# Gate logits from one float32 copy, a shorter choice of experts and a new order of work in a post-norm block on eight cores

### What is the reference?

```python
x = layernorm(x + causal_linear_attention(x) @ W_o)              # no weights in this norm
q_in = rope(x); q, k = q_in @ Wq.T + bq, q_in @ Wk.T + bk; v = x @ Wv.T + bv
attn = softmax(where(causal, q @ k.T / sqrt(8), -inf))           # 16 heads of 8
x1 = layernorm(x + (attn @ v) @ out_proj_w.T + out_proj_b) * ln1_w + ln1_b
gates = softmax(x1 @ gate_w.T + gate_b)                          # 8 experts
top_idx = top_k(gates, 2); top_gates = take_along_axis(gates, top_idx)
moe = sum(take(x1 @ expert_w.T + expert_b, top_idx) * top_gates) # all 8 experts are computed
x = layernorm(x + layernorm(x1 + moe) * ln2_w + ln2_b)           # the last norm has no weights
```

### What does the change do?

ScalarE copies the turned x1 out of the bank once, in float32, into the two buffers that the rotary stage used; the gate logits read this copy in one product per tile. GpSimd now makes the high and low parts for the experts from the copy, in two operations, and the experts wait for them. The expert numbers are compared as unsigned integers, without a cast. For the last sequence the exponentials are scaled by the reciprocal sum ahead of the marks, and experts 2 and 3 (counted from 0; of eight) are scaled by ScalarE and added by GpSimd; a `total` joins them with VectorE's six. The load of the expert biases is issued ahead of the first row-maxima transfers. The lists of all engines are in a new order; the diff shows the core and part of the lists.

```diff
         x1 = [tokens(f"x1_{i}") for i in range(2)]
+        x1T = [r[:, :, :].rearrange("p t d -> p (t d)") for r in (rot_c, rot_t)]
...
                 last.then_inc(c4_ready.sem, 1)
 
             def logits(b):
-                pe.wait_ge(x1_lo_ready.sem, x1_lo_ready.at(b))
-                for t in range(NT):
-                    for part in range(2):
-                        last = mm(chain_bank(b)[:, t * E:(t + 1) * E],
-                                  x1_hl[b % 2][:, part, t * P:(t + 1) * P].bitcast(F32), cut["w_gate"],
-                                  start=part == 0, stop=part == 1)
+                pe.wait_ge(x1T_ready.sem, x1T_ready.at(b))
+                for t in range(NT):
+                    last = mm(chain_bank(b)[:, t * E:(t + 1) * E], x1T[b % 2][:, t * P:(t + 1) * P], cut["w_gate"],
+                              start=True, stop=True)
                 last.then_inc(gl_ready.sem, 1)
 
             def experts(b, ep):
...
                     pe.wait_ge(w_lo_set.sem, w_lo_set.at(0))
                     pe.wait_ge(bias_lo_set.sem, bias_lo_set.at(0))
 
+                if ep == 0:
+                    pe.wait_ge(x1_lo_ready.sem, x1_lo_ready.at(b))
                 last_b, last_ep = expert_bank_user(b, ep)
                 if last_b is not None and (last_b == LAST or last_ep % 2 == 0):
                     for t in range(NT):
...
             lin_output(0)
-            first_warm(9)
-            lin_scores(1)
-            inputs(0)
             value_bias_turned()
             lin_keys(1)
+            lin_scores(1)
+            value_bias_out()
+            first_warm(9)
+            inputs(0)
             first_warm(2)
             queries_keys(0)
             lin_values(1)
             lin_output(1)
             values(0)
-            value_bias_out()
             inputs(1)
             queries_keys(1)
             first_warm(5)
...
-            def x1_high(b):
+            def x1_copy(b):
                 act.wait_ge(c4_ready.sem, c4_ready.at(b))
+                act.wait_ge(rot_ready.sem, rot_ready.at(NB - 1))
                 if b >= 2:
-                    act.wait_ge(ex_ready.sem, ex_ready.at(b - 2))
-                run(x1_hl[b % 2][:, 0, :], chain_bank(b)[:, 0:T], ACT.Copy).then_inc(x1_hi_ready.sem, 1)
+                    act.wait_ge(gl_ready.sem, gl_ready.at(b - 2))
+                    act.wait_ge(x1_lo_ready.sem, x1_lo_ready.at(b - 2))
+                run(x1T[b % 2][:, :], chain_bank(b)[:, 0:T], ACT.Copy).then_inc(x1T_ready.sem, 1)
 
...
-            def x1_low(b):
-                dve.wait_ge(x1_hi_ready.sem, x1_hi_ready.at(b))
-                if b >= 2:
-                    dve.wait_ge(ex_ready.sem, ex_ready.at(b - 2))
-                vec.tensor_tensor(x1_hl[b % 2][:, 1, :], chain_bank(b)[:, 0:T], x1_hl[b % 2][:, 0, :].bitcast(F32),
-                                  ALU.subtract).then_inc(x1_lo_ready.sem, 1)
...
+                if b > 0:
+                    dve.wait_ge(hit_ready.sem, hit_ready.at(b - 1))
                 for t in range(NT):
                     last = vec.max_index(topi[:, t, :], top[:, t, :], lg[:, t, :])
                 last.then_inc(topi_ready.sem, 1)
 
-            def places_float(b):
+            def hits(b):
                 dve.wait_ge(topi_ready.sem, topi_ready.at(b))
-                vec.tensor_copy(topf[:, :, :], topi[:, :, :]).then_inc(topf_ready.sem, 1)
-
-            def hits(b):
-                dve.wait_ge(topf_ready.sem, topf_ready.at(b))
                 if b > 0:
                     dve.wait_ge(sel_ready.sem, sel_ready.at(b - 1))
                 for r in range(2):
                     last = vec.tensor_tensor(hit[:, r, :, :], cut["iota"].unsqueeze(1).to_broadcast([P, NT, E]),
-                                             topf[:, :, r:r + 1].to_broadcast([P, NT, E]), ALU.is_equal)
+                                             topi[:, :, r:r + 1].to_broadcast([P, NT, E]), ALU.is_equal)
...
-                first = ep * (2 if b == LAST else 1)
+                first = (0, None, 2, 4)[ep] if b == LAST else ep
...
             def total(b):
 
                 for t in range(NT):
-                    dve.wait_ge(acc_ready[t].sem, acc_ready[t].at(b))
+                    dve.wait_ge(acc_ready[t].sem, acc_ready[t].at(b, 6 if b == LAST else 4))
                 dve.wait_ge(gated_sum_ready.sem, gated_sum_ready.at(b))
                 vec.tensor_tensor(acc[:, :, 0, :], acc[:, :, 1, :], gated[:, 0, :, :],
                                   ALU.add).then_inc(moe_ready.sem, 1)
...
+            def last_shares():
+                dve.wait_ge(ge_ready.sem, ge_ready.at(LAST))
+                dve.wait_ge(ginv_ready.sem, ginv_ready.at(LAST))
+                dve.wait_ge(gate_ready.sem, gate_ready.at(LAST - 1))
+                vec.tensor_tensor(gsel[:, :, :], ge[:, :, :], ginv[:, :].unsqueeze(2).to_broadcast([P, NT, E]),
+                                  ALU.mult).then_inc(gsel_ready.sem, 1)
+
+            def last_gates():
+                dve.wait_ge(gsel_ready.sem, gsel_ready.at(LAST))
                 dve.wait_ge(sel_ready.sem, sel_ready.at(LAST))
-                dve.wait_ge(ge_ready.sem, ge_ready.at(LAST))
-                dve.wait_ge(gate_ready.sem, gate_ready.at(LAST - 1))
-                vec.tensor_tensor(gsel[:, :, :], ge[:, :, :], sel[:, :, :], ALU.mult).then_inc(gsel_ready.sem, 1)
+                dve.wait_ge(gated_ready.sem, gated_ready.at(LAST - 1))
+                vec.tensor_tensor(gate[:, :, :], gsel[:, :, :], sel[:, :, :], ALU.mult).then_inc(gate_ready.sem, 1)
 
...
             constants()
             feature_map(0)
-            lin_mask(0)
             key_sums(0)
             denominator_terms(0)
+            lin_mask(0)
             feature_map(1)
             denominators(0)
+            key_sums(1)
+            denominator_terms(1)
             lin_residual(0)
             statistics0(0)
             moments0(0)
-            key_sums(1)
-            denominator_terms(1)
             norm0(0)
             rotary(0)
             lin_mask(1)
             lin_residual(1)
+            output_bias()
...
-            gate_sum(3)
             last_selected()
-            shift3(1)
-            gates(3)
+            last_shares()
+            last_gates()
             combine(3, 0)
-            combine(3, 1)
             combine(3, 2)
             combine(3, 3)
             statistics3(2)
+            total(3)
+            moments3(2)
             statistics2(3)
...
+            def x1_parts(b):
+                pool.wait_ge(x1T_ready.sem, x1T_ready.at(b))
+                if b >= 2:
+                    pool.wait_ge(ex_ready.sem, ex_ready.at(b - 2))
+                gp.tensor_copy(x1_hl[b % 2][:, 0, :], x1T[b % 2][:, :]).then_inc(x1_hi_ready.sem, 1)
+                pool.wait_ge(x1_hi_ready.sem, x1_hi_ready.at(b))
+                gp.tensor_tensor(x1_hl[b % 2][:, 1, :], x1T[b % 2][:, :], x1_hl[b % 2][:, 0, :].bitcast(F32),
+                                 ALU.subtract).then_inc(x1_lo_ready.sem, 1)
+
             def gated_sum(b, n):
 
                 pool.wait_ge(gated_ready.sem, gated_ready.at(b, n + 1))
                 gp.tensor_tensor(gated[:, 2 * n, :, :], gated[:, 2 * n, :, :], gated[:, 2 * n + 1, :, :],
-                                 ALU.add).then_inc(pair_ready.sem, 1)
+                                 ALU.add).then_inc((gated_sum_ready if b == LAST else pair_ready).sem, 1)
...
             causal(1, 3)
+            selected(0)
+            x1_parts(0)
             causal(2, 0)
+            causal(2, 1)
             with_biases(2)
-            expert_low()
-            causal(2, 1)
-            selected(0)
+            with_biases(3)
+            first_affine(1)
             causal(2, 2)
             causal(2, 3)
-            first_affine(1)
             gated_sum(0, 0)
+            gated_sum(0, 1)
             causal(3, 0)
-            gated_sum(0, 1)
-            with_biases(3)
+            x1_parts(1)
             selected(1)
             causal(3, 1)
             second_affine(0)
+            causal(3, 2)
             first_affine(2)
+            causal(3, 3)
             gated_sum(1, 0)
-            causal(3, 2)
-            causal(3, 3)
             gated_sum(1, 1)
+            x1_parts(2)
             selected(2)
             second_affine(1)
             gated_sum(2, 0)
             gated_sum(2, 1)
+            x1_parts(3)
             second_affine(2)
+            gated_sum(3, 0)
```

More of the change, by code:

```diff
@@ L783, in _ @@
             b_unit(0, 2, 2)
+            a_unit(1, 2, 2)
+            maxima_turned(1, 0)
+            weighted(0, 1)
             b_unit(0, 3, 0)
-            maxima_turned(1, 0)
-            a_unit(1, 2, 2)
-            weighted(0, 1)
             a_unit(1, 3, 0)
@@ L795, in _ @@
             a_unit(2, 0, 0)
-            a_unit(2, 0, 1)
             b_unit(1, 0, 0)
             b_unit(1, 0, 1)
+            a_unit(2, 0, 1)
             weighted(0, 3)
-            a_unit(2, 0, 2)
-            inputs(3)
             b_unit(1, 0, 2)
```

(238 more changed lines are left out.)

34 lines of the change are left out of this document (14 added, 20 removed).

### What did one profiled run look like?

The page is one execution under the profiler, slowest core; times in us unless marked ns, Lnnn a source line. Parts: engine busy times, 40 slices in busy tenths (PEclk is TensorE's granted clock), DMA queues, the critical chain, the costliest instruction groups (busy, mean ns, idle before and its releaser), DMA issues.

```text
span 139.8 us, 3445 instructions; the slowest of 8 cores (137.2 to 139.8 us)
## 1 busy us (share of the span) xinstructions
PE 110.5 (79%) x943; PEld 90.3 (65%) x953; DVE 98.7 (71%) x317; ACT 71.0 (51%) x181; POOL 69.2 (49%) x79
## 2 busy tenths in 40 slices
PE   0197948966989999999999999999987895987000
PEld 0064627644868887798787968989767794667000
DVE  3924687454999568558985696884876686887981
ACT  4043514342115876967575636567769757436050
POOL 7999100601995688333261964363858934233000
PEclk9999995999999999999999999999999999999655
DMA  1997100053500033000510000000000010000102
GB/s 38 272 270 250 46 0 7 8 142 93 178 34 4 9 92 142 2 7 13 165 57 0 12 0 0 5 7 2 2 5 0 0 42 5 0 0 0 40 0 77
DMA packets 5940, 7.08 MB, mean 51 GB/s; under 512 B 417, under 2 KB 4769, under 8 KB 5922
## 3 DMA queue, kind: packets, MB, share of 16 engines
q1 hardware_dynamic: 5778, 6.77, 16.0%
q10 hardware_dynamic: 144, 0.10, 0.5%
HBM read 3.07 MB, written 0.52 MB: 26 GB/s over the span
## 4 chain that ended last, share of the span: by engine, by line
PE 50%; DVE 22%; issue 12%; DMA 8%; ACT 4%; DVEq 1%; POOL 1%; SPq 0%; ACTq 0%; POOLq 0%
PE bank L634 5%; PE bank L591 5%; PE bank L655 5%; PE bank L596 5%; DMA qk_st<-hl 4%; PE bank L639 4%; DMA pack<-params 4%; DVE mx L1363 3%; PE bank L477 3%; PE bank L724 3%; DVE x_in L1474 2%; PE bank L558 2%; DVE st L1280 2%; PE bank L599 2%; PE bank L696 2%
## 5 line engine op out<-in xcount | busy, mean ns | idle before, releaser
L1363 DVE TENSOR_REDUCE mx<-bank 128x2 f32<-128x512 f32 (+1 forms) x48 | 30.5, 680 | 4.9 <-PE bank L591 2.6
L1008 ACT ACTIVATE shared<-bank 128x512 f32<-128x512 f32 x48 | 27.1, 596 | 13.4 <-PE bank L639 5.8
L1778 POOL TENSOR_SCALAR_AFFINE_SELECT shared<-shared 128x1024 f32<-128x1024 f32 x16 | 17.4, 1092 | 16.5 <-ACT shared L1008 16.5
L724 PE MATMUL bank<-w_hl,x_hl 128*128 128x256 f32 x96 | 15.6, 280 | 0.0
L596 PE MATMUL bank<-qk_st 126*128 126x256 f32 x64 | 13.8, 310 | 0.3 <-DVE mx L1363 0.3
L634 PE MATMUL bank<-qk_st 128*128 128x256 f32 x64 | 13.6, 312 | 0.0
L724 PEld LDWEIGHTS bank<-w_hl,x_hl 128*128 128x128 f32 x96 | 13.6, 188 | 0.0
L1065 ACT ACTIVATE ve<-mv,eps_tile 128x2 f32<-128x2 f32 x16 | 4.7, 295 | 14.6 <-DVE mv L1286 14.6
L591 PE MATMUL bank<-qk_st 126*128 126x128 f32 x64 | 12.0, 309 | 0.0
L655 PE MATMUL bank<-shared,v_aug 128*32 128x256 f32 x128 | 10.6, 390 | 0.7 <-POOL shared L1778 0.7
L1760 POOL MEMSET qk_st<- 128x4096 f32 x3 | 10.5, 3512 | 0.4 <-POOLq L1966 0.4
(11 more groups left out here) (144 smaller groups left out, 254.1 us busy)
## 6 DMA issues: line engine op xcount, KB each, us to landing
qk_st<-hl SPq DMA_DIRECT2D x12, 256.0 KB
pack<-params SPq DMA_DIRECT2D x1, 780.0 KB, 11.8
pack<-params SPq DMA_DIRECT2D x1, 705.0 KB, 10.9
shared<-xt SPq DMA_DIRECT2D x2, 256.0 KB, 5.1
x_in<-x SPq DMA_DIRECT2D x2, 256.0 KB, 7.7
out<-u_lin SPq DMA_DIRECT2D x4, 128.0 KB, 1.9
pack<-params SPq DMA_DIRECT2D x1, 385.0 KB, 7.2
qk_st<-m_hl SPq DMA_DIRECT2D x16, 8.0 KB
```

The source lines that it names most:

```text
L724: last = mm(dst, x1_hl[b % 2][:, part, t * P:(t + 1) * P], w_hl[:, w_part, cols], start=False, stop=(part, w_part) == (0, 1))
L1008: run(dst, src, ACT.Exp, scale=SCALE).then_inc(b_used.sem, 1)
L1363: vec.tensor_reduce(dst, query_bank(b, slot)[:, :].rearrange("p (g x) -> p g x", g=heads), AX.X, ALU.max).then_inc(a_used.sem, 1)
L1778: gp.affine_select(out=blocks, in_=blocks, compare_op=ALU.is_ge, fill=0.0, base=0, pattern=[[0, 2 * G], [1, P]], channel_multiplier=-1).th ...
```

### What were the times without the change?

| | before |
|---|---|
| median of 3 runs, us | 142.03 (141.19 to 142.09) |
| the profiled execution's own time, us | 141.38 |
| its span on the slowest core, us | 139.8 (cores 137.2 to 139.8) |
| busy share PE, PEld, DVE, ACT, POOL | 79, 65, 71, 51, 49% |
| chain that ended last, by engine | PE 50%, DVE 22%, issue 12%, DMA 8%, ACT 4% |

### What did the forecast say?

The prediction took TensorE as full in the middle and, from 100 us on, the last batch's chain through VectorE as setting the end: 142.0 - 1.6 - 0.5 - 0.4 = 139.5 us, range 137.0 to 142.2.

### Faster or slower?

| | before | after |
|---|---|---|
| median, us | 142.06 (141.19 to 142.39, 6 runs) | 138.46 (137.53 to 139.88, 6 runs) |
| profiled execution: time, span of the slowest core | 141.38, 139.8 | 138.30, 136.7 |
| busy share PE, PEld, DVE, ACT, POOL | 79, 65, 71, 51, 49% | 79, 64, 70, 53, 54% |

A forecast was written before the change was run, and what follows sets the result against it.

The forecast's parts named there:

- 1.6 gained: Last sequence's chain at the end: its products and total end near 130.7 instead of 132.28 us.
- 0.5 in the full middle: Middle, where TensorE is full: one more saved set of gate logits gives 0.5 us.
- 0.4 at the start: Key sums of the second pair, moved off the way of the first norm: perhaps 0.4 of their 0.66 us.
- gates 1.9 us earlier: Last sequence: shorter x1 handoff, fewer logit products, no cast, one product less; gates at about 126.1 instead of 128.0.
- experts 0.6 later: Last sequence: the split on GpSimd, behind the gated sums, ends at about 125.1, so experts start 0.6 us later.
- The handoff of x1: Last sequence: with one copy, logits start some 0.15 us after ScalarE's copy ends, 0.65 saved.
- Four products off VectorE for one total: Last sequence's sums: four of sixteen products leave VectorE, 1.04 us, and one total of 0.43 comes.
- The rival of masks held back by the four splits on GpSimd: Splits up to 1.4 us each delay two masks TensorE needs; with tail gain eaten, 144 us; slower 0.14.

### Why the time came as forecast and the account did not

The forecast was 139.5 us from 142.0, made of 1.6 gained in the tail (from the last turning of x1, its transposing on TensorE, to the end), 0.5 in the full middle and 0.4 at the start. Measured is 138.46 from 142.06, and the terms came out otherwise: 2.8 in the middle, 0.3 lost in the tail, nothing to be seen at the start. That they too add up to 2.5 is luck.

**The main cause: the middle, 2.8 us.** From the first score unit to the last turning of x1 the kernel before took 88.1 us on every core, the kernel after 85.3 on seven of eight. The order accounts for half: with all old operations in the new order this stretch is 86.7 on the cores whose clock stayed at 1.00. The rest needs the lighter work in that order, and the logit products are most of it: done twice in the kernel after, with all else as it is, the stretch grows by 1.2 us, to 86.5. TensorE is nearly full there (busy for 83.3 of the 88.1 us before and 81.4 of the 85.3 after), so what it does not do counts. The prediction priced one set of logits at 0.5; three sets lie ahead of the last turning, and the worth of the order was not in the sum. That is the mis-sized term: 0.5 forecast, 2.8 measured. Which moves in the lists give the order's 1.4 us was not tried: a wait of TensorE for a mask (0.7 us) is gone with the order alone, and its other waits change by 0.5 at most, up and down.

**Neither half alone makes the kernel faster.** The old operations in the new order took 142.87 us (ratio 1.007), the new operations in the old order 142.33 (1.002). The new order takes 1.4 us from the middle but leaves the third sequence's work behind the last turning, and with the old, longer gate chain the tail grows from 17.9 to 20.0; the new operations bring it back to 18.2. In the old order the new split on GpSimd holds back the low parts of the expert weights (TensorE waits 1.2 us for them) and a mask (1.2), which eats the lighter logits: the stretch is 88.7.

**The step that failed: "1.6 gained" in the tail.** It took the removed links off the end one for one, gates 1.9 us earlier and experts 0.6 later, and put what the new order does to the tail at nothing. (It also read the end of the sixteen products before as 132.28; the row gives 128.78 + 3.70 = 132.48, so by its own steps the gain was 1.8.) The experts were near: TensorE starts them 3.0 us after the turning, before 2.2. The gates were not: from the turning to the gates it is 6.2 us, before 5.7. In the new list VectorE idles 1.16 us for the logits, and the third sequence's total, moments and statistics then stand between the top two and the next step, 1.35 us (120.93 to 122.28); before they filled the wait. The two crosses give sizes, on cores whose clock stayed at 1.00: the new operations shorten the tail by 1.8 us in the new order (20.0 to 18.2) and by 0.6 in the old (17.9 to 17.3), but the new order lengthens it by 2.1 with the old operations and by 0.9 with the new.

Three runs went after those leftovers, each on top of the last. With a buffer of its own for the last sequence's sums, and its gates ahead of the leftovers, the gates came at 5.1 us and the tail stayed the same, since VectorE then waited for a GpSimd step of the third sequence (0.70 us) and for ScalarE's and GpSimd's part (0.37). With that part ahead as well, VectorE waited 0.80 us for a shift of the third sequence, and the tail was 18.6. With that shift behind, it fell to 17.5 on all cores. So leftovers in the in-order lists are shown to hold 0.7 us of the tail: one chain that is shortened soon meets another of like length. But 17.5 is only 0.4 less than before; where the rest of the forecast 1.6 lies no run shows.

**What held.** The handoff of x1: the logits start 0.15 us after the copy ends, as forecast. Four products off VectorE for one total: put back alone, the tail grows by 0.9 us (forecast 0.6). The rival of masks held back by the four splits on GpSimd did not come in the kernel after, where TensorE's wait of 0.7 for a mask is gone; it did come where the split was put into the old order.

**The start** gave nothing that can be told from chance: the first score unit starts at 31.9 us on the median core in both, with 31.1 to 33.8 before and 30.7 to 33.2 after. In the profiled executions the median core's span fell by 2.3 us, while the median time fell by 3.6. Most of that gap lies in which execution of the kernel before was profiled: over the executions that the ratios count and whose cores are on record (26 before, 5 after), the median core's span fell from 138.75 to 135.5 us and the slowest core's from 140.2 to 136.7. What made the others before longer than the profiled one was not traced.

### What carries over to other kernels?

A link cut from a dependent chain is worth at most its distance to the next-longest chain; with in-order lists that next chain is often a previous tile's leftovers in the same queue, so look at what stands right behind the cut in every list. When operations and orders change together, run both crosses: here neither alone gained anything, and both together 2.6%. Work moved to another engine is free only if nothing that a third engine waits for stands behind it there: behind the split on GpSimd, TensorE waited 1.2 us for weights and 1.2 for a mask.

### What did the runs show of the hardware?

TensorE's granted clock fell from 1.00 to 0.50 (from 2.4 to 1.2 GHz) on some cores of a program and not on others, after like waits. With the new operations in the old order, TensorE stood still for 1.55 us before the last experts; on one core three products then took 0.85 us and no longer 0.53. The stretch from the last turning of x1 to the end was 18.4 us on that core and four others whose clock fell too, but 17.3 and 17.4 on two whose wait was 1.56 and whose clock stayed at 1.00. With the logits done twice the clock fell near 115 us on five cores, and the stretch to the last turning was 88.1 and not 86.5. As the slowest core is the metric, such a fall on one core is enough to lengthen the time; why it came on some cores and not on others is open.

A VectorE add of two SBUF operands (128x256) took 0.84 us beside a GpSimd subtraction of 0.72 and ended 0.28 after it (121.77 and 121.49); the same add took 0.41 when GpSimd was idle. The Trainium skill, page "SBUF — State Buffer", section "SBUF: two separate sides", states that when a VectorE operation with two SBUF inputs and a GpSimd operation that reads SBUF meet, the one that starts first holds the ports that they share for its whole instruction and the other is blocked. The rows agree: GpSimd's subtraction, which started first, kept its 0.72, and the add took 0.43 longer and ended only after it.
